# Two-layer graph attention over 3,327 nodes: the search of the first listed tile rearranged, pauses among the first late gathers

**Trace summary.** How to read it: one execution, slowest core, us unless ns; L and a number is a source line. 1 busy time by engine, 2 the same in 40 slices (tenths; PEclk the granted TensorE clock), 3 DMA queues, 4 the chain that set the end, 5 groups by cost and what they waited for, 6 DMA issues and landing times.

```text
span 373.1 us, 7319 instructions; the slowest of 8 cores (353.2 to 373.1 us)
## 1 busy us (share of the span) xinstructions
PE 302.6 (81%) x2632; PEld 259.0 (69%) x2632; DVE 235.1 (63%) x719; ACT 168.2 (45%) x455; POOL 190.4 (51%) x215
## 2 busy tenths in 40 slices
PE   0265798977998999999999999999999968575460
PEld 0254597856877888888888888888888857463130
DVE  6948978187673668687685767667644325176552
ACT  1001245533535754658555755485555544232121
POOL 7047991842865455656545555545353534626500
PEclk9995879999999999999999999999999989976966
DMA  5993897793143524325171615312110111201201
GB/s 162 310 258 93 173 296 251 206 292 125 48 152 136 202 61 140 134 65 211 34 244 41 228 44 170 117 36 59 30 42 12 49 38 38 61 32 39 56 0 52
DMA packets 15641, 44.18 MB, mean 118 GB/s; under 512 B 5464, under 2 KB 8221, under 8 KB 14032
## 3 DMA queue, kind: packets, MB, share of 16 engines
q0 software_dynamic: 8688, 30.53, 26.2%
q1 hardware_dynamic: 6912, 13.13, 12.3%
HBM read 44.58 MB, written 5.58 MB: 134 GB/s over the span
## 4 chain that ended last, share of the span: by engine, by line
PE 55%; DMA 10%; DVE 9%; issue 9%; ACT 7%; another core or an unknown queue 4%; POOL 1%; SPq 1%; DVEq 0%; POOLq 0%
PE f_BS L663 10%; PE f_BZ L685 10%; PE f_BT L696 7%; DMA f_adj<-adj_own 6%; PE f_BT L631 6%; PE f_BT L704 5%; PE f_BT L619 5%; PE f_BX L645 4%; DMA f_adj<-adj,f_gidx 3%; ACT f_prob L961 2%; DVE f_found L1163 2%; PE f_BL L717 2%; PE f_BP L672 2%; PE f_BS L659 2%
## 5 line engine op out<-in xcount | busy, mean ns | idle before, releaser
L500 POOL DMA_INDIRECT f_xe<-x,f_idx x102 | 104.9, 1029 | 82.0 <-issue 47.6
L663 PE MATMUL f_BS<-f_xeT,f_U 128*128 128x128 f32 x408 | 54.1, 287 | 0.0
L685 PE MATMUL f_BZ<-f_probT,f_xe 128*128 128x128 f32 x408 | 52.3, 281 | 1.6 <-ACT f_crow L1010 1.1
L663 PEld LDWEIGHTS f_BS<-f_xeT,f_U 128*128 128x128 f32 x408 | 49.1, 197 | 5.8 <-issue 5.7
L1163 DVE FIND_INDEX8 f_found<-f_ones,f_adj 128x8 uint32<-128x840 f32 x52 | 52.7, 1028 | 0.0
L685 PEld LDWEIGHTS f_BZ<-f_probT,f_xe 128*128 128x128 f32 x408 | 47.6, 191 | 4.8 <-ACT f_crow L1010 1.3
L1294 DVE TENSOR_REDUCE f_negtop<-f_BS 128x4 f32<-128x512 f32 (+1 forms) x26 | 17.7, 680 | 50.2 <-PE f_BS L663 50.1
L961 ACT ACTIVATE f_prob<-f_BS,f_negtop 128x128 f32<-128x128 f32 x102 | 36.0, 369 | 21.7 <-DVE f_negtop L1294 21.7
L948 ACT ACTIVATE f_U<-f_BT 128x512 f32<-128x512 f32 x52 | 28.6, 609 | 27.0 <-PE f_BT L631 17.3
L973 ACT ACTIVATE f_Z<-f_BZ 128x512 f32<-128x512 f32 (+1 forms) x52 | 29.5, 607 | 15.8 <-remote 9.4
L631 PE MATMUL f_BT<-f_qT,f_wkT 64*128 64x128 f32 (+1 forms) x416 | 31.4, 291 | 3.5 <-issue 2.3
(11 more groups left out here) (224 smaller groups left out, 466.8 us busy)
## 6 DMA issues: line engine op xcount, KB each, us to landing
f_adj<-adj_own SPq DMA_DIRECT2D x2, 1680.0 KB, 21.1
x_table<-f_zeros SPq DMA_DIRECT2D x13, 258.0 KB
f_adj<-adj_own SPq DMA_DIRECT2D x2, 840.0 KB, 8.4
f_xe<-x,f_idx POOLq DMA_INDIRECT x102
f_wq<-Wq SPq DMA_DIRECT2D x1, 512.0 KB, 10.9
f_wkT<-WkT SPq DMA_DIRECT2D x1, 512.0 KB, 15.5
f_wv<-Wv SPq DMA_DIRECT2D x1, 512.0 KB
f_wo<-Wo SPq DMA_DIRECT2D x1, 512.0 KB
```

Source lines behind the costliest of these rows:

```text
L500: pool.indirect_dma_start(out=xe[:, b, g, :], out_offset=None, in_=dram["x"], in_offset=bass.IndirectOffsetOnAxis(ap=idx_all[:, t, k:k + 1 ...
L663: mm = nc.tensor.matmul(BS[:, g * P:(g + 1) * P], U[t % 2][:, c, k, :], xeT[u % 2][:, c, g, :], start=False, stop=g == n - 1 and c == DC - ...
L685: mm = nc.tensor.matmul(BZ[c][:, g * P:(g + 1) * P], xe[:, u % RING_XE, g, c * P:(c + 1) * P], probT[u % 2][:, g, :], start=True, stop=True)
```

**Old kernel.**

| what | value |
|---|---|
| time, median of 3 runs | 374.67 us (372.19 to 390.52) |
| the profiled execution | 374.72 us, span 373.1 us on its slowest core |
| spans of cores 0 to 3 | 366.0, 373.1, 369.7, 371.4 us |
| spans of cores 4 to 7 | 353.2, 355.0, 356.4, 354.3 us |
| busy: TensorE, VectorE, ScalarE, GpSimd | 81%, 63%, 45%, 51% |
| TensorE busy from 115 to 260 us | 142.5 of 145 us |
| `pick` of tile 3 ends | 90.8 us |
| gathers of the second kind | 8, from 314.49 to 324.42 us, 1.27 us apart |
| row stores behind the first kind | 309.79 and 311.08 us |
| last row stores | 330.40, 331.85 and 335.75 us |

**Reference program.**

```python
# x: (3327, 256) f32; adj: (3327, 3327) of 0 and 1, density 0.0012
# layer 0: masked attention of 8 heads, keys of 64
adj0 = maximum(adj, eye)
q, k, v = x @ Wqs[h], x @ Wks[h], x @ Wvs[h]
scores = q @ k.T * 64 ** -0.5 + 0.01 * eye - 1e16 * (1 - adj0)
att = softmax(scores)
x = layernorm(x + sum over h of (att @ v) @ Wo[h])
# layer 1: graph attention and graph convolution, gated
a_gate = sigmoid(concat([adj @ x, x]) @ Wa.T + ba);  b_gate likewise with Wb, bb
h = x @ W_sa
e = where(adj, exp(-leaky_relu(h @ a[:256] + (h @ a[256:]).T, 0.01)), 0)
x_a = e / (sum(e) + 1e-5) @ h;  x_b = adj @ (x @ W_gcnb) + b_gcnb
x = layernorm(x + sigmoid(a_gate * x_a + b_gate * x_b))
```

**Patch.** On VectorE and TensorE, in units 2 and 3: the copy of unit 4's neighbours is made ahead of tile 3's segments, the edges stand behind the maximum of unit 3, `place` and `pick` on the two sides of that unit's `normalise`, and the scan of tile 4 is no longer split. On TensorE `offsets` stands ahead of the key queries and `codes` behind them. On GpSimd every gather of the first two kinds gets a pause ahead of it.

```diff
--- before.py
+++ after.py
@@ -581,7 +581,9 @@
 
                                         pool.wait_ge(s_scan, NT)
                                         pool.wait_ge(s_scat, 16 * (s + 1))
-                                        gather_sources(pool, k)
+                                        for g in range(NG):
+                                            stand_apart()
+                                            gather_sources(pool, k, slice(g, g + 1))
 
                     pool.wait_ge(s_scat, 16 * NT)
                     for p in range(OWNT - 2, len(PARTS)):
@@ -845,12 +847,13 @@
                             scores(u)
                             project(t - 1)
                             turn_neighbours(u + 1, 1)
+                            if t + 2 == OT:
+                                offsets(OT)
                             if t + 1 < NT:
                                 key_queries(t + 1, 1)
+                            if t + 2 == OT:
+                                codes(OT)
                             weigh(u - 1)
-                            if t + 2 == OT:
-                                offsets(OT)
-                                codes(OT)
 
                     def gather_sums(i):
 
@@ -1467,9 +1470,10 @@
                     list_rows()
                     normalise(1)
                     list_nodes()
+                    ahead_of = 2 * (OT - 1)
                     for u in range(2, NU):
                         t = u // 2
-                        if u + 1 < NU:
+                        if u + 1 < NU and u + 1 != ahead_of:
                             neighbours(u + 1)
                         if u % 2 == 0:
                             maximum(u)
@@ -1482,7 +1486,8 @@
                             for s in ending:
                                 node_terms(s)
                             if t + 2 == OT:
-                                scan(OT)
+                                neighbours(ahead_of)
+                                scan_segments(OT, range(SEGS))
                             elif t + 2 < NT:
                                 place(t + 2)
                             if u == NU - 4:
@@ -1495,21 +1500,24 @@
                             maximum(u)
                             if u == NU - 1:
                                 masks()
-                            if t + 3 < NT:
+                            if t + 2 != OT and t + 3 < NT:
                                 scan_segments(t + 3, range(1))
+                            if t + 2 == OT:
+                                scan_edges(OT)
                             if u < NU - 1:
                                 residual(t - 1)
+                            if t + 2 == OT:
+                                place(OT)
                             normalise(u)
+                            if t + 2 == OT:
+                                pick(OT)
                             if u == NU - 1:
                                 arguments(0)
                                 weights(0)
                                 residual(t - 1)
                             moments(t - 1)
-                            if t + 2 == OT:
-                                place(OT)
-                                pick(OT)
                             if t + 3 < NT:
-                                scan_segments(t + 3, range(1, SEGS))
+                                scan_segments(t + 3, range(t + 2 != OT, SEGS))
                             if t + 2 == NT:
                                 too_large()
 
```

**After the run.** Faster: a run takes 3.5% less time than it did.

The changed kernel takes 360.71 us (median of 4 runs, 359.06 to 360.88) against 374.18 us before (372.19 to 390.52, 4 runs): 0.965 times the time before, 95% interval 0.959 to 0.971. It is faster by 3.5%, 13.5 us. Two further executions of the changed kernel took 360.07 and 372.12 us. In the second, cores 0 and 1 took 366.4 and 370.5 us at granted clocks of 0.922 and 0.931; why, no run shows. Executions in which one die is over 1% longer than the other at a lower clock, or that are over 1.5% above the fastest of their kernel, stay out of every ratio in this text.

The account below looks back on a forecast made before the run. TensorE was taken to wait on VectorE around the first listed tile, and engines to stall beside back-to-back late gathers: 374.7 - 4.5 (search) - 4 (end) = 366.2 us, range 359.5 to 372.0.

Parts of the forecast that it names:

- the end's term: Late gathers, run eight back to back twice: pauses end half of 5.3 us TensorE gaps and smaller ones, gaining about 4 us.
- The search's term: Around the first listed tile: reordered VectorE and TensorE work removes TensorE waits of 5.3 us, counted as 4.5 us.
- The cost of the pauses: GpSimd, late gathers: 3.8 us more per kind; first has slack, second ends about 328.3 us, ahead of the 330.4 us store.
- The way to slower: Pauses leave stalls, second kind delays last row stores and VectorE regrouping unit 3's maximum, 4 us each: 382.5 us; chance 0.05.
- paused gathers see no stall: Early gathers with a pause, 1.74 us apart against 1.27 us, show no such stall beside them; no size of its own.

Follow-up runs that it names:

- the fifth: Changed kernel with each kind's eight pauses together ahead of its eight gathers instead of between them, on another chip: 372.86 us, 0.997 of before.

**Why the prediction was right, and where it was too small.**

The prediction was 366.2 us with a range of 359.5 to 372.0 us and 57% for faster by over 2%. The kernel took 360.71 us against 374.18 us, inside the range, by both of the causes named: the search rearranged around the first listed tile, and pauses that end stalls beside the late gathers. Its sum was 8.5 us where 13.5 us were measured.

- **Main cause: the pauses end stalls beside the late gathers.** Layer 1 gathers in kinds, eight gathers in each of the first two. In the kernel before, while the eight of a kind follow each other 1.27 to 1.30 us apart, VectorE and ScalarE of the four cores of one die stand for microseconds with their inputs ready (VectorE for 6.8 us at the longest on the slowest core), and TensorE behind them. With a pause between these gathers (1.72 us apart) this is gone. With the pauses alone and the old search the kernel took 367.55 us against 375.72 us, 8.2 us less. With the new search and the same pauses all ahead of the gathers it took 372.86 us against 373.53 us on another chip, no difference. With the pauses in the first kind of gathers only, the stalls stayed in the second kind (26.0 to 27.1 us up to the last projection's end where undisturbed cores take 16.1 us), and with the pauses in the second only, in the first (29.3 to 30.7 us up to the last scores against 24.1 us).
- **The step that was mis-sized is the end's term, 4 us.** It took 5.3 us of gaps ahead of two TensorE instructions, and smaller gaps that it did not list, and counted half. The runs show that the stalls went entirely, and that the gaps on TensorE were the small part of them. On the slowest cores the stretch to the last scores fell from 29.3 to 24.1 us and that to the end of the last projection from 23.8 to 16.3 us: 12.7 us. Less the 3.4 us that the pauses cost, the term is 9.3 us. Before the change VectorE stood 7.0 us and 5.7 us, and ScalarE 9.4 us in three waits, all put down to "remote"; those lines should have been priced. Part of the second stretch is the clock. TensorE stood several times for up to 2.7 us from 316 us on; its granted clock was 0.76 of 2.4 GHz on average between 319 and 333 us on the slowest core before, some of it at the lower level of 1.2 GHz, and the eight matmuls of the last projection took 3.51 us. After the change the clock was 1.00 from 307 to 314 us on the slowest core and they took 1.97 us.
- **The search's term, 4.5 us, held.** TensorE's four waits in units 3 to 6 added up to 5.3 us and fell to 0.5 us. From the feature transposes of tile 2 to those of tile 4 the slowest core gained 5.7 us (47.4 to 41.6 us), the mean of the cores 3.3 us (45.0 to 41.6 us). With the search alone the same stretch is 41.2 to 41.8 us on all eight cores, with the pauses alone 43.7 to 47.5 us, so the search makes this gain. The time of the search alone, 372.32 us against 375.72 us, scattered too widely (366.82 to 377.92 us) to show it. TensorE was busy 142.6 of the 145 us from 115 to 260 us on the slowest core after, as before, so nothing gave the gain back.
- **The cost of the pauses was sized right and misplaced.** 8 x 0.47 = 3.8 us of GpSimd time per kind was forecast; 3.4 us appeared, as a longer way from the last projection to the gathers behind the last store. The prediction said that the second kind takes back part of the gain and gave no size; it expected that kind to end ahead of the next row store, because that store was dated by the old timeline. Once TensorE no longer stalls, the stores come up earlier and queue behind the paused gathers. Cores that never stalled pay this in full: cores 4 to 7 ended at 353.0 to 356.8 us, and at 350.7 to 353.4 us with the search alone.
- **The way to slower did not come.** It had the pauses leave the stalls, with 382.5 us (its two terms of 4 us give 382.7). The regrouped VectorE work delayed no score maximum: the one of unit 3 is at 79.7 us after and was at 81.3 us before.
- **That paused gathers see no stall was read on one core, and it does not hold on all.** On core 1 before it is so. On core 3 before, ScalarE stood idle up to 55.70 us beside early gathers 1.72 us apart, with its input written by 52.5 us, and with the late pauses alone it stood so for 3.9 us on core 3, up to 55.66 us. That the late pauses worked in full, on every core of the profiled execution, is more than this premise supports, and in part luck.
- **One core was read.** The page shows the slowest one. The spans of before, 366 to 373 us on one die and 353 to 356 us on the other at clocks of 0.931 to 0.945, already said that something beside the program's own order held four cores. Reading one of the others would have given the full price of the stalls: 24.1 against 29.3 us and 16.1 against 23.8 us, and at the same time the floor, 353 to 356 us plus the cost of the pauses less the gain of the search.

What remains open is what holds the engines. On the slowest core before, the DMA view of 290 to 308 us, which covers the first stall, has packets of the gathers' queue and none of an instruction queue, so there is no sign of a late load of code. The same holds for its second stall (314 to 328 us) and for both stalls of cores 0, 2 and 3.

```profile
## 3 DMA queue, kind: packets, MB, share of 16 engines
q0 software_dynamic: 432, 0.80, 16.8%
issues: line engine op xcount, KB each, median us to landing
f_adj<-x_table,f_idx POOLq DMA_INDIRECT x8
```

ScalarE stood as well as VectorE (idle times of 10.7 to 15.2 us beside 9.6 to 12.8 us on cores 0 to 3), and with its input ready: for 3.9 us up to 304.46 us on the slowest core. The Trainium skill, "SBUF — State Buffer", section "Who interferes with whom", has only VectorE and GpSimd share ports, under an exclusive lock, and ScalarE on its own; by that rule the lock could hold VectorE and not ScalarE, and the trace shows both held. That the signals between engines arrive late would fit "remote" and the inputs that were ready, but no run here measures it.

**What to carry to other kernels.**

Compare the cores before pricing a wait: where one die is slower at the same granted clock, a core of the other die shows what each stretch costs undisturbed. When an engine stands with ready inputs beside a run of indirect gathers, put pauses between them, and as a control the same pauses ahead of them. Look for stops beside other gathers on every core before relying on it. A pause is paid by whatever queues next on GpSimd, and that must be dated by the timeline after the gain, not before it.

**What was not expected of the hardware.**

- Beside eight late indirect gathers in a row, 1.27 to 1.30 us apart, VectorE stood idle for up to 7.0 us and ScalarE for up to 12.0 us at a time on one die, 6.8 and 11.0 us of it with the input written. With pauses between the gathers of both late kinds, 1.72 us apart, there was no such stop beside them on any core of two profiled executions (the whole change, and the pauses alone).
- The distance between gathers does not decide it alone. Core 5 before gathered 1.27 us apart and had no stop, nor had any core after the change beside the last ten gathers, which have no pauses and stand 1.26 to 1.48 us apart; with the late pauses alone VectorE stood idle there for 2.3 us on core 2 and 4.6 us on core 3. And beside early gathers 1.72 us apart ScalarE stood for 3.2 us (core 3 before) and 3.9 us (core 3 with the late pauses alone) with its input written.
- The long stalls beside the late gathers were on the four cores of one die: cores 0 to 3 in four kernels, cores 4 to 7 in the fifth, which ran on another chip. No wait of the other die's cores is put down to "remote" in any of the seven profiled executions.
- The first stall ended about 3 us behind the last gather: on core 1 before, the last gather of the first kind was issued at 301.50 us, and ScalarE and VectorE went on at 304.46 and 304.60 us.
